# ScalarE makes the causal attention's spread copies and reciprocals, VectorE the first quantisations, and the attention starts seven slots ahead

**Trace summary.** The page is one execution under the profiler, slowest core; times in us unless marked ns, Lnnn a source line. Parts: engine busy times, 40 slices in busy tenths (PEclk is TensorE's granted clock), DMA queues, the critical chain, the costliest instruction groups (busy, mean ns, idle before and its releaser), DMA issues.

```text
span 798.9 us, 21582 instructions
## 1 busy us (share of the span) xinstructions
PE 693.8 (87%) x8592; PEld 457.1 (57%) x8592; DVE 619.9 (78%) x1452; ACT 376.2 (47%) x724; POOL 359.7 (45%) x569
## 2 busy tenths in 40 slices
PE   4799999989999974358888897999999999999995
PEld 4356655556666651125555564666667766666673
DVE  7757999986999978647999876477777777777765
ACT  2466666433444433213333345566665665665640
POOL 5246767563445526475677442233333433333320
PEclk9889999999999996559999999999999999999998
DMA  8100000000000000000000000000000000000000
GB/s 260 63 2 3 2 2 2 3 1 3 2 2 3 3 2 0 0 1 2 2 3 2 3 2 2 1 2 5 4 5 7 5 5 4 5 4 6 5 5 9
DMA packets 8646, 8.84 MB, mean 11 GB/s; under 512 B 1186, under 2 KB 7266, under 8 KB 8420
## 3 DMA queue, kind: packets, MB, share of 16 engines
q1 hardware_dynamic: 8548, 7.47, 3.1%
HBM read 6.42 MB, written 1.05 MB: 9 GB/s over the span
## 4 chain that ended last, share of the span: by engine, by line
PE 60%; DVE 28%; issue 6%; POOL 3%; ACT 2%; DMA 0%; SPq 0%; ACTq 0%; POOLq 0%; DVEq 0%
PE M L278 18%; PE sA L278 18%; PE OB L278 11%; PE sB L278 7%; DVE mx L1443 5%; DVE big L1413 4%; PE M L644 3%; DVE rden L1377 3%; DVE mm_hl L1450 2%; DVE fitr L1431 2%; DVE xn_all L1288 2%; DVE mm_hl L1451 2%; PE M L718 1%; DVE big L1502 1%; DVE hmax L1505 1%
## 5 line engine op out<-in xcount | busy, mean ns | idle before, releaser
L878 ACT ACTIVATE probs<-sB 128x1024 f32<-128x1024 f32 x64 | 65.5, 1024 | 79.7 <-PE sB L278 79.7
L1443 DVE TENSOR_REDUCE mx<-sA 128x8 f32<-128x1024 f32 x64 | 78.1, 1220 | 24.8 <-PE sA L278 23.5
L1217 POOL TENSOR_TENSOR big<-big,lr 128x512 f32<-128x512 f32 x48 | 48.7, 1042 | 69.9 <-ACT lr L980 69.9
L1078 POOL TENSOR_SCALAR rs<-mom 128x1 f32<-128x1 f32 (+1 forms) x100 | 19.5, 195 | 126.3 <-DVE mom L1285 120.3
L278 PE MATMUL sA<-zz,qk 32*128 32x512 f32 x256 | 76.3, 671 | 0.0
L278 PE MATMUL sB<-zz,qk 32*128 32x512 f32 x256 | 75.4, 663 | 0.0
L1142 POOL TENSOR_TENSOR zz<-qk,head_sb 128x512 f32<-128x512 f32 x64 | 65.2, 1039 | 12.0 <-ACT qk L934 10.8
L278 PE MATMUL M<-lwkv,xcT 128*128 128x512 f32 x128 | 65.5, 613 | 0.0
L1082 POOL TENSOR_TENSOR rs<-rs,halves 128x1 f32<-128x1 f32 (+1 forms) x100 | 56.8, 568 | 8.3
L278 PE MATMUL OB<-probs,vz 128*32 128x128 f32 x1536 | 51.9, 275 | 3.4 <-DVE oT L1381 2.4
L1288 DVE TENSOR_SCALAR xn_all<-x_res,mom,rs 128x128 f32<-128x128 f32 x80 | 44.4, 578 | 9.0 <-POOL rs L1082 9.0
(11 more groups left out here) (279 smaller groups left out, 1817.8 us busy)
## 6 DMA issues: line engine op xcount, KB each, us to landing
x_res<-x_dram SPq DMA_DIRECT2D x4, 256.0 KB, 4.0
wide_sb<-wide_in_dram SPq DMA_DIRECT2D x1, 1024.0 KB, 6.2
out_dram<-x_res SPq DMA_DIRECT2D x16, 64.0 KB, 1.5
lwkv<-l_wkv_dram SPq DMA_DIRECT2D x1, 512.0 KB
sqx_sb<-sq_x_dram SPq DMA_DIRECT2D x1, 384.0 KB, 6.3
rope_sb<-rope_in_dram SPq DMA_DIRECT2D x1, 320.0 KB, 9.0
sqd_sb<-sq_d_dram SPq DMA_DIRECT2D x1, 256.0 KB
lwq<-l_wq_dram SPq DMA_DIRECT2D x1, 256.0 KB
```

The lines of the kernel that those rows point to most:

```text
L878: a(half_of(probs_of(ph, c), u), sB[:, :].rearrange("p (h t) -> p h t", t=T), ACT.Exp, scale=SCALE)\
L1217: p.tensor_tensor(qkn[n % 2][:, k, :].rearrange("p (h e) -> p h e", e=LD), qkr[n % 2][:, k, :].rearrange("p (h e) -> p h e", e=LD), spanne ...
L1443: v.tensor_reduce(mx[hf][:, :], sA[:, :].rearrange("p (h t) -> p h t", t=T), AX.X, ALU.max)\
```

**Timings so far.**

| What | Value |
|---|---|
| Median of 3 runs | 799.86 us (798.02 to 800.85) |
| Profiled execution, its own time | 800.67 us |
| Its span | 798.9 us |
| PE (TensorE matmul) busy | 693.8 us, 87% |
| DVE (VectorE) busy | 619.9 us, 78% |
| ACT (ScalarE) busy | 376.2 us, 47% |
| POOL (GpSimd) busy | 359.7 us, 45% |

**Task.**

```python
x = x + _L0_attn_ref(_layernorm(x), ...)
x = x + _L0_xattn_ref(_layernorm(x), ctx_1024, ctx_1024, ...)
x = x + _L0_ffn_ref(_layernorm(x), ...)      # third block
x = x + _L1_attn_ref(_layernorm(x), ...)     # fourth block, causal, 16 heads of 8
x = x + _L1_xattn_ref(ctx_1024, _layernorm(x), mask, ...)
x = x + _L1_ffn_ref(_layernorm(x), ...)      # sixth, weight and rows on a 6 bit grid

# third block
def _act_fake_quant(x, clip_factor):
    scale = sigmoid(clip_factor) * max(abs(x)) / 127        # over the whole tensor
    return clip(round(x / scale), -128, 127) * scale
xq = _act_fake_quant(x, clip_x[0])
gate, up = xq @ quant(w_gate).T, xq @ quant(w_up).T         # 352 columns
h = _act_fake_quant(silu(gate) * up, clip_down[0])
return h @ quant(w_down).T

# fourth block, in effect
q, k, v = x @ Wq.T, x @ Wk.T, x @ Wv.T                      # to 16 heads of 8
scores = where(causal, q k^T / sqrt(8), lowest)
return (softmax(scores) @ v) @ Wo.T
```

**Modification.** The diff is cut to what acts on order, place and engine. The repeated products of qkz (two of 128 x 512 on GpSimd for a tile) become eight ScalarE copies of 128 x 128 with a per-partition scale, straight from the projection's bank; VectorE's reciprocal of the softmax denominators becomes exp(-ln(d)) on ScalarE. The first of four quantisations of the hidden layer's input, and the first five of sixteen of its output, are made by VectorE in three operations each, where GpSimd made four. The lead on TensorE goes from nine slots to seven, with three unread 512-column matmuls added in each of its odd slots. The sixth block's weight rounding (`fp6`, 13 VectorE operations) goes from the start of the hidden layer to slots -2, 0, 2 and 4, and its transpose from the hidden layer to slot 33.

```diff
             def pair(ph, u, causal, before):
                 if on_s:
-                    pe_until.wait_ge(ph + "_qkz", 2 * (us // 2) + 2)
+                    pe_until.wait_ge(ph + "_qkz", 2 * (us // 2) + (1 if causal else 2))
                 if on_t:
+                    pe_until.wait_ge(ph + "_qkz", 2 * (u // 2) + 2)
...
             def causal_attention():            # TensorE
-                for u in range(-9, NU + 4):
+                pe_until.wait_ge("c_scale", 1)
+                for u in range(-7, NU + 4):
+                    if u < 0 and u % 2:
+                        unread(3)
                     pair("d", u, True, (("b_h", G * CH), ("b_h", G * CH)))
...
-                        f = (u + 9) // 2
+                        f = (u + 7) // 2
                         if 0 <= f < B:
                             pe_until.wait_ge("c_hq", f + 1)
...
-                        f = (u + 5) // 2       # transpose of tile f, now behind the q, k, v of tile f - 1
-                            pe_until.wait_ge("d_vz", f - 1)
...
                         f = (u + 3) // 2
-                            pe_until.wait_ge("d_xT", min(f + 2, B))
-                            pe_until.wait_ge("d_qkT", f)
+                            pe_until.wait_ge("d_xT", f + 1)
+                            pe_until.wait_ge("d_qkz", 2 * f)
                             put(M[0][:, T:2 * T], SQ["a1_q"], xcT[f % 2][:, 0, :])
...
+                        f = (u + 5) // 2
+                        if 0 <= f < B:
+                            pe_until.wait_ge("d_xn", f + 1)
+                            pe_until.wait_ge("d_qkz", 2 * (f - 1))
+                            pe_until.wait_ge("d_xT", f)
+                            transpose(M[0][:, 0:T], xn_all[:, f, :], ident[:, :]).then_inc(s_("d_T"), 1)
...
+            def masked(f, i):                  # ScalarE
+                act_until.wait_ge("d_S", 2 * (f - 2) + 2)
+                act_until.wait_ge("d_ST", 2 * (f - 2) + 2)
+                for g in range(GH):
+                    last = a(qkz[f % 2][:, i, g, :], M[0][:, (1 + i) * T:(2 + i) * T], ACT.Copy, scale=head_of[:, g:g + 1])
+                last.then_inc(s_("d_qkz"), 1)
+
+            def reciprocals(c):
+                act_until.wait_ge("d_pv", c + 1)
+                act_until.wait_ge("d_oT", c)
+                a(rden[:, :], OB[:, T:2 * T], ACT.Ln).then_inc(s_("d_rd"), 1)
+                act_until.wait_ge("d_rd", 2 * c + 1)
+                a(rden[:, :], rden[:, :], ACT.Exp, scale=-1.0).then_inc(s_("d_rd"), 1)
...
                     if 0 <= u + 1 < NU:
                         shift_row("d", u + 1)
+                    if u % 2 == 0 and 0 <= (u - 2) // 2 < B:
+                        reciprocals((u - 2) // 2)
+                    f, i = (u + 3) // 2, u % 2
+                    if 0 <= f < B and u >= -3:
+                        masked(f, i)
...
-                for g in range(G):             # GpSimd, hidden layer
+                for g in range(1, G):
                     quantised_x(g)
...
-                for u in range(-11, NU + 5):   # GpSimd, causal attention
+                for u in range(-9, NU + 5):
                     if u % 2:
-                        f = (u + 11) // 2
-                        if 0 <= f < B:
+                        f = (u + 9) // 2
+                        if 5 <= f < B:
...
-                        f = (u + 2) // 2
-                        if 0 <= f < B:
-                            pool_until.wait_ge("d_qkT", f + 1)
-                            masked("d", f, "x_ST")
...
             def quotient(ph, c):               # VectorE
-                link(v.reciprocal(rden[:, :], OB[:, T:2 * T]))
+                if ph == "d":
+                    dve_until.wait_ge("d_rd", 2 * c + 2)
+                else:
+                    link(v.reciprocal(rden[:, :], OB[:, T:2 * T]))
...
+            def quantised_h(f):
+                dve_until.wait_ge("c_hq", f)
+                link(v.tensor_scalar(hq32, hT[:, :, f * T:(f + 1) * T], sc[:, 11:12], QMAX, ALU.mult, ALU.min))
+                link(v.tensor_scalar(hq32, hq32, -QMAX - 1.0, RNE, ALU.max, ALU.add))
+                dve_until.wait_ge("c_pe", f - 1)
+                v.tensor_scalar(hq[f % 2], hq32, -RNE, 1.0, ALU.add, ALU.mult).then_inc(s_("c_hq"), 1)
...
-                fp6(f1d[:, :], f1w[:, :], "w_fp6")
+                quantised_x0()
...
                 v.reciprocal(sc[:, 11:12], sc[:, 10:11]).then_inc(s_("c_scale"), 1)
+                dve_until.wait_ge("c_scale", 1)
+                quantised_h(0)
...
-                for u in range(-8, NU + 6):
+                quantised_h(1)
+                for u in range(-6, NU + 6):
...
+                        if f + 2 < 5:
+                            quantised_h(f + 2)
                     if 0 <= u + 1 < NU:
                         maxima("d", u + 1)
...
+                    if u in (-2, 0, 2, 4):
+                        fp6(f1d[:, :], f1w[:, :], "w_fp6", ((u + 2) // 2,))
```

More of the change, by code:

```diff
@@ L544, in hidden_layer @@
                         put(BB[2 * c + 1][0:m, :], wguT[:, CH + c, 0:m], xqT[:, :]).then_inc(s_("b_gu"), 1)
-                pe_until.wait_ge("w_fp6", 1)
-                transpose(M[0][:, 0:T], f1d[:, :], ident[:, :]).then_inc(s_("w_psum"), 1)
                 whole_max(M[2], sc[:, 6:7], "b_hmax", "b_hrow", "b_htop", "b_hgmax")
@@ L568, in causal_attention @@
                             last.then_inc(s_("c_pe"), 1)
-                        f = (u + 5) // 2
-                        if 0 <= f < B:
-                            pe_until.wait_ge("d_xn", f + 1)
-                            pe_until.wait_ge("d_vz", f - 1)
-                            pe_until.wait_ge("d_xT", f)
-                            pe_until.wait_ge("w_sb", 5)
-                            transpose(M[0][:, 0:T], xn_all[:, f, :], ident[:, :]).then_inc(s_("d_T"), 1)
                         c = (u - 3) // 2
@@ L659, in first_latent @@
                     pe_until.wait_ge("l_lcT", 2)
-                    pe_until.wait_ge("d_vz", B)
+                    pe_until.wait_ge("d_qkz", 2 * B)
                     put(M[0][:, :], lcT[0][:, 0, :], lwq[:, :]).then_inc(s_("l_qk"), 1)
@@ L675, in first_latent @@
                     l_turn(0, 0, 1)
+                    pe_until.wait_ge("d_mTs", NU)
+                    pe_until.wait_ge("w_fp6", 1)
+                    transpose(M[2][:, 0:T], f1d[:, :], ident[:, :]).then_inc(s_("w_psum"), 1)
                 if u == 34:
-                    pe_until.wait_ge("d_mTs", NU)
+                    pe_until.wait_ge("w_sb", 5)
                     pe_until.wait_ge("l_qkn", 2)
@@ L914, in hidden_layer @@
                             .then_inc(s_("b_silu"), 1)
-                act_until.wait_ge("w_psum", 3)
-                a(f1T[:, :], M[0][:, 0:T], ACT.Copy).then_inc(s_("w_sb"), 1)
                 nc.scalar.preload_act_table_set("natural_log_exp_and_others")
+            def masked(f, i):
+                act_until.wait_ge("d_S", 2 * (f - 2) + 2)
+                act_until.wait_ge("d_ST", 2 * (f - 2) + 2)
+                if f < 2:
+                    act_until.wait_ge("x_ST", NU)
+                for g in range(GH):
[7 more added lines that the diff above has]
+                a(rden[:, :], rden[:, :], ACT.Exp, scale=-1.0).then_inc(s_("d_rd"), 1)
             def causal_attention():
@@ L1004, in first_latent @@
                 if u == 33:
+                    act_until.wait_ge("w_psum", 3)
+                    a(f1T[:, :], M[2][:, 0:T], ACT.Copy).then_inc(s_("w_sb"), 1)
                     act_until.wait_ge("d_pv", B)
@@ L1192, in causal_attention @@
                     else:
-                        f = (u + 8) // 2
+                        f = (u + 6) // 2
                         if 0 <= f < B:
                             rstd("c_mom", "c_rs", f + 1, mom[:, f, 1:2], (rs[:, f, 0:1], rs[:, f, 1:2]))
-                        f = (u + 2) // 2
-                        if 0 <= f < B:
-                            pool_until.wait_ge("d_qkT", f + 1)
-                            masked("d", f, "x_ST")
                         c = (u - 4) // 2
@@ L1260, in link, with fp6 @@
                 dve.wait_ge(s_("dve_chain"), chained[0])
-            def fp6(dst, src, done):
+            def fp6(dst, src, done, parts=(0, 1, 2, 3)):
                 T_, P_, HALF, R_, UP = (f6[:, i, :] for i in range(5))
@@ L1266, in blocks @@
                     return t.rearrange("p (k e) -> p k e", e=32)
[L1268 to L1279, removed]
@@ L1280, in fp6 @@
-                v.tensor_tensor(blocks(dst), blocks(R_), spanned(f6s[:, 0, :], 32), ALU.mult).then_inc(s_(done), 1)
+                if 0 in parts:
+                    link(v.tensor_reduce(f6s[:, 0, :], blocks(src), AX.X, ALU.max, apply_absolute_value=True))
+                    link(v.tensor_scalar(f6s[:, 0, :], f6s[:, 0, :], 1.0 / 7.5, 1e-30, ALU.mult, ALU.max))
+                    link(v.reciprocal(f6s[:, 1, :], f6s[:, 0, :]))
```

(28 more changed lines are left out.)

**Outcome.** The kernel now needs 3.0% less time.

The changed kernel takes 774.47 us, the median of 4 runs (771.86 to 779.68), against 799.33 us before, now the median of 4 runs; the ratio estimated over all runs is 0.9696, 95% interval 0.9635 to 0.9758. The time lies inside the range of the prediction.

What follows compares the result with a forecast made beforehand. The prediction took GpSimd's quantisations to bound the kernel before the first score and a full VectorE after it. Its terms, 7 + 1 + 1.5 + 11 + 2 - 1.5 = 21 us, led from 799.9 to 779 us, between 769 and 790.

Steps and rivals of the forecast that it cites:

- VectorE is full and sets the tile of 8.6 us: After the first score matmul, VectorE, busy 9.47 us of every 10, was taken to bound the kernel at 8.6 us a tile.
- The reciprocal's move: In each tile, taking the reciprocal off VectorE was to free 0.95 us there.
- The hold-up by GpSimd: In each tile, VectorE's small subtraction was read as held up by GpSimd; moving the spread copies returns at least 0.5 us.
- TensorE's busy time: In the tiles, TensorE's 8.56 of 10 us busy was to make 7.4 us a tile the next bound.
- The steady part: Ten tiles with VectorE full fall from 8.6 to about 7.5 us, 11 us; the last six give 2 us.
- The lead: Between the hidden layer's second scale and the first score: three-operation quantising on VectorE and two slots fewer give 7 us.
- The unread matmuls: In the slots after the first score, where the granted clock was 0.50, they lift it sooner, giving 1 us.
- The first quantisation on VectorE: In the hidden layer, making the first quantisation on VectorE was to give about 1.5 us.
- The weight rounding in four slots: Putting the weight rounding into four slots was to cost 1.5 us back.
- its late transpose: The transpose belonging to the weight rounding, moved later, was to cost nothing that shows.
- The rival: ScalarE's eight copies ahead of exponentials and maxima slow every slot by up to 0.6 us, 810 us; chance of slower 0.06.

**Why the prediction was right, and which of its steps were not.**

The main cause of the 25 us is a tile of the causal attention that fell from 8.6 to 7.2 us, 14.7 us of the span; the earlier start of that attention gave 12.1 us in the traces. The tile fell because two waits of TensorE went, and neither part of the change did much for the attention without the other. With the two moves to ScalarE alone (spread copies and reciprocals) the tile took 8.32 us, with all the rest of the change but not the moves 8.47 us, with both 7.21 us. Between the first and the last row maxima the traces have, in the same order, 137.6, 135.4 and 118.9 us, and 133.6 us in the kernel before. The whole kernel took 795.1 us with the moves alone (4 us less than before), 788.5 us with the rest alone (11 us less, the earlier start), and 774.5 us with both. So 10 us come from neither alone.

The first wait, shown by runs: GpSimd's products of 128 x 512 overlapped VectorE's cast and subtraction behind the row maxima, which then took 0.54 and 0.97 us in every second slot and not 0.17 each. Two such products a tile, added to the changed kernel and read by nobody, took it to 788.3 us and the tile to 8.46 us; the same products started behind the two small operations, and out of the way of GpSimd's other work, gave 779.5 us and 7.28 us. The Trainium skill has this in "SBUF — State Buffer", sections "SBUF: two separate sides" and "Who interferes with whom": VectorE and GpSimd share a pair of ports by an exclusive lock; a VectorE operation takes part if it runs in a mode that uses two ports, or if it has two inputs in SBUF and the GpSimd operation reads SBUF; whoever starts first holds the pair for the whole instruction, and the other fully blocks. The trace agrees: with the added products, cast and subtraction ended at 402.27 and 403.27 us, the products at about 402.2 and 403.25. The Trainium skill's section "Who interferes with whom" also says that a reduction never contends on this chip, and nothing here speaks against it: the row maxima took 1.23 us with a product beside them for part of their time and 1.22 without.

The second wait, in part argued: TensorE transposed the next tile ahead of the q, k, v products, and these waited for ScalarE's copy of it, behind ScalarE's other work. With the moves to ScalarE alone the tile took 8.32 us; with the transpose behind the products as well, 7.57 us and 785.7 us. The wait for the copy, 3.1 us in a stretch of 55, went. In the same step the cast of every second slot, which GpSimd's quantisation had drawn out, fell from 0.85 to 0.18 us, so the share of the copy's wait in this gain of 9 us stays open.

Point by point:

- VectorE is full and sets the tile of 8.6 us: wrong, though the tile fell as forecast. With the reciprocals put back on VectorE alone it was busy 9.1 of 10 us and the tile stayed at 7.21 us; with the spread copies back on GpSimd alone it was busy 8.4 of 10 and the tile took 8.46. The busy share of before, 9.47 of 10 us, counted time in which VectorE was held up. What set the tile was a chain: TensorE waited for the two drawn-out operations and for ScalarE's copy of the transposed tile. That the tile still fell about as far as forecast (8.6 to 7.2 us, forecast 7.5) is in part luck, as the next two points offset each other.
- The reciprocal's move is worth 0.95 us a tile: it is worth nothing. With it put back the kernel took 773.4 us. ScalarE's logarithm and exponential make VectorE wait 1.17 us at the place where the reciprocal took 0.97.
- The hold-up by GpSimd gives at least 0.5 us a tile more: the right mechanism, under-priced. It is worth 1.25 us a tile (8.46 against 7.21), 13 us in the time.
- TensorE's busy time, 7.4 us a tile, is the next bound: right. It is busy 9.93 of 10 us at 7.2.
- The steady part comes to 11 and 2 us, less 1.5 for the weight rounding, 11.5 in all: 14.7 us in the traces. Of what the forecast put into a tile, the reciprocal was too large by its whole 0.95 us and the hold-up too small by 0.75, and the wait for the transposed tile (0.67 us a tile in the kernel before) was not in it at all.
- The lead gives 7 us: right. The first score was forecast 11.5 us behind the second scale and came at 11.4, where it was 19.0, so 7.6 us.
- The unread matmuls lift the clock sooner, 1 us: seen in the traces, not in the times. The first row maxima followed 1.5 us behind the start of the first score, not 2.7, with the granted clock at 1.00 there and not 0.50. Without the unread matmuls they came 2.7 us behind it again, at 0.50. But that kernel took 772.3 us, so the whole time shows no gain. Lead and clock together took the stretch from scale to maxima from 21.7 to 12.9 us, 8.8 us.
- The first quantisation on VectorE gives 1.5 us: 3.3 us from scale to scale. VectorE's three operations took 1.4 us where GpSimd's four took 3.1. The rest I had not counted: the weight rounding at the head of the hidden layer, drawn out by the same hold-up (operations of 0.29 us elsewhere took 0.57 to 1.16), kept VectorE from its first product until 312.9 us, 2.2 us after ScalarE had its part ready.
- The weight rounding in four slots costs 1.5 us, and its late transpose nothing that shows: neither was tried alone. What the forecast did not have is a new wait of some 2 us near the end, made by the moved copies. In slot 28 TensorE's first product of the latent attention now waits for the last four spread copies, and the last interval takes 11.3 us against 9.1 before. With the copies back on GpSimd it took 9.1 us again.
- The rival, that ScalarE's list would hold up every slot: it did not in the full change, where TensorE was busy 9.93 of 10 us. The kernel with the moves alone shows that it was near: there TensorE waited for the transposed tile's copy, which stood behind spread copies and exponentials, and the tile took 8.32 us.

**What to carry to other kernels.**

Before an operation is moved off a full engine, look at which of its operations stand in the chain and whether they take as long as the same form does elsewhere: here two operations of 0.17 us that took 0.54 and 0.97 were worth 13 us, and one of 0.95 us that always took 0.95 was worth nothing. Where GpSimd works on SBUF beside VectorE, place it so that it does not meet the short operations that another engine waits for; the same work, moved by about a microsecond, cost 9 us less. And where two waits end close together, price them together: the moves alone gave 4 us and the rest of the change alone 11, both 25.

**What the runs showed of the hardware.**

In these traces a VectorE cast, subtraction or normalisation that meets a GpSimd operation on SBUF is not slowed in proportion but ends with it, within some 0.15 us; the row maxima's reduction kept its 1.23 us beside one. At the end of the cross attention a VectorE normalisation of 128 x 128, 0.34 us elsewhere, took 1.80 us. The timeline of the changed kernel, 302 to 305 us:

```profile
302.59 1.80 POOL L1197 MEMSET big<- 128x2048 f32 x1
302.67 1.80 DVE L1314 TENSOR_SCALAR xn_all<-x_res,mom,rs 128x128 f32<-128x128 f32 x1 [0.95 <-POOL rs L1108]
```

The memset ends at 304.39 us and the normalisation at 304.47. This clearing is in the kernel before as well, and nothing in the change touches it; what it costs was not tried.

Times also differ where no edit acts, and the granted clock goes with it. In the profiled executions the first scale of the hidden layer, ahead of everything in which the kernels differ, comes between 299.3 and 306.9 us. In the latest of them, the changed kernel, the clock was 0.50 from 289 to 294 us. So differences of 2 or 3 us between single traces are read by stretch, not by span.
